# Memory attention with 128-row key chunks: eleven of 128 and one of 92 in place of twelve of 125

**Profile.** How to read it: one execution, slowest core, us unless ns; L and a number is a source line. 1 busy time by engine, 2 the same in 40 slices (tenths; PEclk the granted TensorE clock), 3 DMA queues, 4 the chain that set the end, 5 groups by cost and what they waited for, 6 DMA issues and landing times. The chain is left out here.

```text
span 2776.1 us, 40770 instructions
## 1 busy us (share of the span) xinstructions
PE 2451.1 (88%) x15041; PEld 1558.2 (56%) x15041; DVE 1886.2 (68%) x3196; ACT 1329.5 (48%) x1854; POOL 1058.7 (38%) x673
## 2 busy tenths in 40 slices
PE   6587979949999999999999985769999999999878
PEld 2345858835444444444444423348778778877657
DVE  2324359968888888888888824666866766676443
ACT  0112225511777777777777770334444444444211
POOL 0000017722667676777767670131331232133000
PEclk9697989965999999999999996879999999999989
DMA  9372216788243524364352002010000000000012
GB/s 285 82 178 67 88 39 199 215 174 107 40 63 54 66 40 63 48 78 57 47 70 30 31 27 72 13 51 6 19 24 18 9 21 24 6 18 13 31 44 72
DMA packets 183144, 179.72 MB, mean 65 GB/s; under 512 B 110905, under 2 KB 163240, under 8 KB 179647
## 3 DMA queue, kind: packets, MB, share of 16 engines
q1 hardware_dynamic: 182986, 177.61, 30.4%
HBM read 134.58 MB, written 42.42 MB: 64 GB/s over the span
## 5 line engine op out<-in xcount | busy, mean ns | idle before, releaser
L1279 DVE TENSOR_REDUCE qa_rmax<-qa_pa 128x1 f32<-128x500 f32 x1344 | 823.0, 673 | 142.7 <-PE qa_pa L1181 140.4
L1323 ACT ACTIVATE qa_e<-qa_pb,qa_lnb 125x896 f32<-125x896 f32 x768 | 732.7, 1006 | 231.7 <-PE qa_pb L1213 230.6
L1151 POOL CAST qa_r<-qa_e 125x1792 f16<-125x1792 f32 x384 | 646.7, 1688 | 326.4 <-ACT qa_e L1323 325.0
L1181 PE MATMUL qa_pa<-k_operand,q_operand 48*128 48x500 f32 x1536 | 538.1, 459 | 50.5 <-DMA k_operand<-k_dram 26.9
L1181 PEld LDWEIGHTS qa_pa<-k_operand,q_operand 48*128 48x128 f32 x1536 | 259.4, 196 | 355.5 <-DVE qa_rmax L1279 297.0
L1213 PE MATMUL qa_pb<-q_operand,k_operand 50*125 50x448 f32 x1536 | 401.7, 409 | 4.3 <-ACT qa_e L1323 4.2
L1225 PE MATMUL qa_pv<-qa_e,qa_ones 125*32 125x448 f32 x3072 | 371.3, 555 | 0.9 <-POOL qa_r L1151 0.9
L1647 PE MATMUL ga_ps<-ga_w,ga_ctp 128*125 128x512 f32 x1152 | 298.3, 405 | 11.9 <-DVE ga_ctp L1785 11.9
L1617 POOL TENSOR_TENSOR ga_rstd<-ga_ss,halfneg 125x4 f32<-125x4 f32 x96 | 96.7, 1007 | 513.3 <-DVE ga_ss L1838 511.5
L1647 PEld LDWEIGHTS ga_ps<-ga_w,ga_ctp 128*125 128x125 f32 x1152 | 207.1, 187 | 60.3 <-issue 16.2
L1213 PEld LDWEIGHTS qa_pb<-q_operand,k_operand 50*125 50x125 f32 x1536 | 194.2, 185 | 40.8 <-ACT qa_e L1323 26.1
(11 more groups left out here) (376 smaller groups left out, 3262.1 us busy)
## 6 DMA issues: line engine op xcount, KB each, us to landing
k_operand<-k_dram SPq DMA_DIRECT2D x192, 187.5 KB, 6.8
k_dram<-kv_kT SPq DMA_DIRECT2D x96, 250.0 KB, 3.2
ctxT<-in_ctxT SPq DMA_DIRECT2D x16, 750.0 KB, 17.3
ga_ct<-in_ctxT SPq DMA_DIRECT2D x32, 375.0 KB, 3.2
m0cN<-in_ctx SPq DMA_DIRECT2D x8, 1344.0 KB
m1cN<-in_ctx SPq DMA_DIRECT2D x8, 1344.0 KB
L1w<-in_L1w SPq DMA_DIRECT2D x28, 384.0 KB
v_dram<-kv_kv SPq DMA_DIRECT2D x24, 448.0 KB
```

The costliest lines, as they stand in the source:

```text
L1151: pool.tensor_copy(r[:, at:at + 4, :], e[:, at:at + 4, :]).then_inc(sem["qa_rounded"], 1)
L1181: last = pe.matmul(pa[:, SLOTS[n % 3], 0:SEG], qop[p:p + PART, hd % QBUF, at:at + 128], kop[p:p + PART, hd % KBUF, u * SEG:(u + 1) * SEG], ...
L1279: dve.tensor_reduce(rmax[:, h // 2 % 2, t, col:col + 1], pa[:, SLOTS[n % 3], 0:SEG], AX.X, ALU.max)\
L1323: act.activation(e[:, at:at + 2, :], pb[0:CH, bank:bank + 2, 0:TQ], ACT.Exp, bias=lnb[0:CH, :])\
```

**Starting point.**

- median of 3 runs: 2782.13 us
- profiled execution: 2777.89 us, its span 2776.1 us
- mean granted TensorE clock in it: 0.929 of full speed
- busy: TensorE, VectorE, ScalarE: 88%, 68%, 48% of the span
- layer 0's memory attention: from about 15.7 us to 104.7 us
- layer 1's memory attention: from about 140.7 us to 206.5 us

**Reference program.**

```python
def _L0_xattn_ref(hidden_states, memory_tokens, memory_mask):      # and _L1_xattn_ref, word for word the same
    scale = 1.0 / jnp.sqrt(D)
    scores = jnp.einsum('bsd,bmd->bsm', hidden_states, memory_tokens) * scale
    scores = jnp.where(memory_mask[:, None, :], scores, -1e30)
    attn = jax.nn.softmax(scores, axis=-1)
    readout = jnp.einsum('bsm,bmd->bsd', attn, memory_tokens)
    valid_b = jnp.any(memory_mask, axis=-1)
    return jnp.where(valid_b[:, None, None], readout, 0)
...
x = x + _L0_xattn_ref(_layernorm(x), ctx_2048, mask_BxS2_bk0)
x = x + _L0_ffn_ref(_layernorm(x), ...)
x = x + _L1_xattn_ref(_layernorm(x), ctx_2048, mask_BxS2_bk0)
...
```

**Change tried.** The keys of a batch are cut into eleven chunks of 128 and a last one of 92. Memory row 128c + p of a batch now lies in partition p, place c, so each partition receives eleven separate rows of 1 KB where it had three runs of 4 KB. The first transfer of a batch covers 128 partitions (1408 rows), the second 92 partitions with one row each; before they covered 112 and 13 partitions with twelve rows each. The exponential reads and writes in natural order. The copy of the third bank of turned probabilities becomes two copies, one of three chunks and one of the 92 rows. The number of matmuls and transposes, and their widths, stay as they are.

```diff
+ROW = 128
+REST = M - (NCH - 1) * ROW
...
-        cN = st.enter_context(nc.sbuf_tensor(tag + "cN", [CH, 4, NCH, D], F32))
+        cN = st.enter_context(nc.sbuf_tensor(tag + "cN", [ROW, 4, NCH, D], F32))
...
+        rows = lambda c: min(ROW, M - c * ROW)
...
-                src = dram["ctx"][b].rearrange("(n p c) d -> p n (c d)", n=NB, p=CH)
-                dst = cN[:, b % 4, :, :].rearrange("p (n c) d -> p n (c d)", n=NB)
-                for p in (slice(0, LONG), slice(LONG, CH)):
-                    sp.dma_start(dst[p], src[p]).then_inc(core.cN_loaded[b % 4].sem, 16)
+                src = dram["ctx"][b]
+                sp.dma_start(cN[:, b % 4, 0:NCH - 1, :], src[0:M - REST].rearrange("(c p) d -> p c d", p=ROW))\
+                  .then_inc(core.cN_loaded[b % 4].sem, 16)
+                sp.dma_start(cN[0:REST, b % 4, NCH - 1, :], src[M - REST:M]).then_inc(core.cN_loaded[b % 4].sem, 16)
...
-                    dve.tensor_copy(probsT[:, 4 * r:4 * r + 4, :],
-                                    ps[0:CH, t % 2, r, :].rearrange("p (c q) -> p c q", q=128))\
-                       .then_inc(sig["ma_probs_dve"].sem, 1)
+                    full = min(4, NCH - 1 - 4 * r)
+                    ins = dve.tensor_copy(probsT[:, 4 * r:4 * r + full, :],
+                                          ps[:, t % 2, r, 0:128 * full].rearrange("p (c q) -> p c q", q=128))
+                    if r == 2:
+                        ins = dve.tensor_copy(probsT[0:REST, NCH - 1, :], ps[0:REST, t % 2, r, 128 * full:128 * full + 128])
+                    ins.then_inc(sig["ma_probs_dve"].sem, 1)
...
-                act.activation(probs[:, t % 2, :].rearrange("q (n c p) -> q n c p", n=NB, p=CH),
-                               ps[:, t % 2, :, 0:W].rearrange("q n (p c) -> q n c p", p=CH),
+                act.activation(probs[:, t % 2, :].rearrange("q (n w) -> q n w", n=NB), ps[:, t % 2, :, 0:W],
...
-                        last = pe.transpose(ps[0:CH, t % 2, r, (c % 4) * 128:(c % 4 + 1) * 128],
-                                            probs[:, t % 2, c * CH:(c + 1) * CH], core.ident[:, :])
+                        n = rows(c)
+                        last = pe.transpose(ps[0:n, t % 2, r, (c % 4) * 128:(c % 4 + 1) * 128],
+                                            probs[:, t % 2, c * ROW:c * ROW + n], core.ident[:, :])
...
-                                         probsT[:, c, SLOT * j:SLOT * (j + 1)], cN[:, b % 4, c, :],
+                                         probsT[0:rows(c), c, SLOT * j:SLOT * (j + 1)], cN[0:rows(c), b % 4, c, :],
```

More of the change, by code:

```diff
@@ L193, in stage_memory_attention @@
     with ExitStack() as st:
-        cN = st.enter_context(nc.sbuf_tensor(tag + "cN", [CH, 4, NCH, D], F32))
+        cN = st.enter_context(nc.sbuf_tensor(tag + "cN", [ROW, 4, NCH, D], F32))
         probs = st.enter_context(nc.sbuf_tensor(tag + "probs", [128, 2, M], F32))
-        probsT = st.enter_context(nc.sbuf_tensor(tag + "probsT", [CH, NCH, 128], F32))
+        probsT = st.enter_context(nc.sbuf_tensor(tag + "probsT", [ROW, NCH, 128], F32))
         mask_u8 = st.enter_context(nc.sbuf_tensor(tag + "mu8", [B, M], U8))
@@ L267, in _ @@
                     act.wait_ge(sig["ma_read"].sem, sig["ma_read"].at(t))
-                act.activation(probsT[:, 4:8, :], ps[0:CH, t % 2, 1, :].rearrange("p (c q) -> p c q", q=128),
+                act.activation(probsT[:, 4:8, :], ps[:, t % 2, 1, :].rearrange("p (c q) -> p c q", q=128),
                                ACT.Copy).then_inc(sig["ma_probs_act"].sem, 1)
```

**Effect.** The kernel now needs 0.7% less time.

The changed kernel took 2760.35 us (median of five runs, 2752.01 to 2766.43) against 2778.09 us for the kernel before beside it (five runs, 2774.94 to 2784.78): a ratio of 0.993, 95% interval 0.9905 to 0.9955.

A forecast was written before the change was run, and what follows sets the result against it. The prediction took DMA transfers of cN to bound the kernel where the change acts; 4 to 5 us more in layer 0 and about 4 in layer 1, a little under 9 us together, gave 2790 us, range 2768 to 2825.

The forecast's parts named there:

- transfers set the pace: Layers 0 and 1: TensorE waits 5.88 and 7.13 us, then 1.18 and 1.57 us, for cN rows, with DMA engines full.
- The compute side: Matmuls, transposes and exponential keep counts and widths; VectorE's extra small copy per step hides behind running readout matmuls.
- the sum one of packets alone: cN loads: same bytes in four times as many packets, 7.3 us a batch against 6.7, 0.6 us more.
- The term that it had: 1 KB rows add 4 to 5 us in layer 0, about 4 in layer 1, a little under 9 us in all.
- 74 ns a packet: Whole queue: 30.4% of 16 engines' 2776 us over 182986 packets, 971 bytes on average; 210 GB/s at full load.
- 229 GB/s as what a full queue gives for runs of 4 KB: cN loading from 142 to 190 us, engines full: at this rate a batch's 1.54 MB cost 6.7 us.
- The fast side: cN loads at 287 GB/s, 5.4 us a batch; layer 0 wins about 10 us, layer 1 some 4; 2768 us; chance 0.27.
- The slow tail: Each batch's 92-partition transfer on few engines adds 1.7 us where an even share is 0.4; some 20 us over both layers.

**Why the prediction was wrong.**

The main cause of the measured gain is the width of the big transfer: 128 partitions in one piece, where there were 112 and 13. It lifts the rate at which the memory rows come from 229 to 335 GB/s. Two kernels show it. With the 128 partitions kept and the short rows undone (runs of 4 and 3 KB) the kernel took 2758.31 us, as fast as the changed one (2760.35). With the rows, the addresses and the compute of the changed kernel and its transfer cut into 112 and 16 partitions it took 2804.86 us, against 2778.91 us for the kernel before, run alongside. The number and the size of the transfers are not the cause: the kernel with runs of 4 and 3 KB sent three per batch (1024, 384 and 92 KB) and loaded at 383 GB/s.

**That transfers set the pace was right.** In the kernel before the DMA engines were full through most of layer 0's attention and of layer 1's, and TensorE waited 13.0 and 4.0 us for rows. After, it waits 2.9 us and not at all. The compute side did stay as it was: the exponential 1512 and 1510 ns, the readout matmul 379 ns in either.

**The step that failed was to make the sum one of packets alone: four times as many of them, 0.6 us more for a batch, a little under 9 us in all.** It put the change of partitions, from 112 and 13 to 128 and 92, at nothing. The term that it had came out: rows of 1 KB on the old partitions made the kernel 9 us slower (2787.92 against 2778.91 us, with an interval of 2 to 11 us by the ratio; 213 against 227 GB/s over layer 1). Part of that is luck. The forecast took 74 ns a packet from a whole queue in which 110905 of 183144 packets are under 512 B. An estimate from packets and engine share in full stretches of layer 1 gives 78 ns for rows of 1 KB on 112 and 13 partitions (3158 packets in 14 us, share 1.10), and 53 ns for such rows on 128 and 92 (3949 in 12 us, share 1.08): the price of a packet hangs on the partitions. And in layer 0 the loss came as waits for ctxT (11.1 us against 3.3) and not for cN (12.2 against 13.0).

The omitted term is about minus 27 us: 2787.92 with short rows on 112 and 13 partitions, 2760.35 with short rows on 128 and 92. The trace before held a sign of it. The forecast read 229 GB/s as what a full queue gives for runs of 4 KB, though the loads of ctxT, of 128 partitions and 6000 bytes in each, went at 406 GB/s with engines as full. The view of 8 to 16 us, when they load, says:

```profile
DMA packets 605, 3.25 MB, mean 406 GB/s; under 512 B 64, under 2 KB 64, under 8 KB 605
```

For cN, from 70 to 84 us, it is 802 packets and 3.06 MB, 58 of them under 512 B, at 219 GB/s. An estimate from these counts, without the packets under 512 B, and the engines' busy share (0.98 and 1.03) gives 0.23 us of an engine for a packet of 6000 bytes and 0.31 us for one of 4 KB. Where the shorter packet takes longer, bytes and packets alone do not set its price, and the diff changed the thing in which the two loads differed most, the partitions.

**What 112 partitions lose.** The kernel before lost in two places. While its small piece, 13 partitions, was moving, the rate of the whole queue fell to 105 to 176 GB/s for about 1.4 us per batch. With that piece left out for batches 4 to 7, the rate in layer 0 rose from 219 to 243 GB/s only: the piece of 112 partitions is slow as well. In layer 1 the waits before the readouts of steps 1 and 2 fell in the same kernel from 1.18 and 1.57 to 0.25 and 0.28 us: there the small piece was most of what TensorE waited for. Two even halves of 64 partitions, in place of one transfer of 128 in the changed kernel, were slower still, 193 GB/s and 2817.88 us. So neither unevenness nor a small piece is needed; in these runs, what counts is that one transfer covers all partitions.

That is what the page "SBUF — State Buffer" of the Trainium skill states, under "Door 1: The DMA port swizzle": a transfer is limited by how many of the 16 DMA ports of SBUF its partitions reach, and partitions 0 to 63 reach one half of the ports, 64 to 127 the other. Under "Can I just issue two DMAs to hit both halves?" it says that two transfers do not make up for it. The runs agree: the halves went at 193 GB/s, where an estimate from that page's figures, eight ports of 27.2 GB/s, is 218. By the page's table partitions 112 to 124 lie on four ports, an estimate of 109 GB/s; the dips of the kernel before show 105 to 176, in slices that can hold parts of its neighbours. No view here shows which engine or port a packet took, so the ports are the page's account; the dependence on the partitions is what the runs show. For the 112 partitions the loss is measured, and how they crowd is only argued.

**The fast side was in the prediction, with too low a rate and too little behind it.** Its rival, with chance 0.27 for any gain over 0.2%, took 287 GB/s, from x rows of 1 KB in a half-empty queue, and gave 10 us of layer 0 and 4 us of layer 1, 2768 us in all. The measured rate was 335 GB/s and the time 2760.35 us. Layer 1 gave 3.5 us. Layer 0 gave 15.1: some 10 us of waits, and 5.5 us because the readouts of two steps fell from 8.05 and 8.27 us to 5.40, since the granted clock no longer dropped behind an idle TensorE (0.67 and 0.57 before in the stretches that hold them). Longer waits for ctxT, 4.9 us against 3.3, took a little back. In layer 1 faster loads could give no more, because TensorE no longer waits for them: with runs of 4 and 3 KB, at 383 GB/s, it took 62.0 us, at 335 GB/s 61.6.

**The slow tail, some 20 us for 92 partitions on few engines, did not come.** With that remainder sent as 80 and 12 partitions the kernel took 2757.91 us, and the rate in the full stretch was 329 GB/s against 335. About 3 us at most of layer 0 can be laid to it, and that is not settled.

**What to carry to other kernels.**

When a queue is full, divide each load's rate by that of the fastest load in the same trace before you price packets; a factor near two that the length of the runs does not explain (here 1.8) is a reason to test the shape of the transfer in SBUF. Let the big transfer cover all 128 partitions in one piece, and put the odd rows in a small remainder: eleven chunks of 128 and one of 92 beat twelve of 125, even with four times the packets for these loads. A long wait for a load can cost more than itself: after 5.88 and 7.13 us of it the readout ran mostly at the lower clock and took 8.05 and 8.27 us instead of 5.40; after 1.2 to 1.6 us it took 5.40.

**What the runs showed of the hardware.**

- Loads from HBM with the engines full, by shape: 128 partitions at 6000 bytes 406 to 410 GB/s, at 4 and 3 KB 383, at 1 KB 335; 112 partitions at 4 KB 243; 64 partitions at 1 KB 193; while 13 partitions at 4 KB moved, 105 to 176. The rates of the rows of 1 KB and of the 4 and 3 KB runs include the small transfer of 92 partitions.
- The price of 1 KB against 4 KB was small on either layout: 213 against 227 GB/s on 112 and 13 partitions, 335 against 383 on 128.
- Issuing the first four transfers of cN took 1.74 us with runs of 4 KB and 10.88 us with rows of 1 KB, on 112 and 13 partitions.
- Cutting a transfer of 128 partitions at 112 cost 44.5 us end to end, by the medians (2804.86 against 2760.35), and cutting it in the middle 57.5 us (2817.88). The DMA engines show as full in the loading stretches of every one of these kernels, with a share of 1.00 at 410 GB/s and of 1.14 at 193: the busy share does not tell a fast load from a slow one.
